# Difference products of a dynamic-programming table stacked to 128 rows, and meeting sums taken once per pair of waves

## The edit

The subtrahends of three of the four differences of a pair are copied by ScalarE to partitions 64 to 127 of the tile WS, and one product with a 128-row matrix (identity above, its negative below) replaces two products with 64 rows. The fourth difference (left, first row) stays as it was. The last wave, with one row, keeps the products of before. The meeting sums of waves 20 to 25 are taken for two waves at a time, after the odd one and ahead of the differences. The start of the walks comes from one float16 product with two rows instead of two float32 products with one row. The minima, scans and shuffles go on using partitions 0 to 63 of WS.

```diff
@@ -187,7 +187,7 @@
...
         DP = PT[0:HB, :, :, :].rearrange("p h c t -> p (h c t)")[:, 3 * SL:3 * SL + RW * W].rearrange("p (r n) -> p r n", r=RW)
-        WS = sb("WS", [HB, RW + 1, 1 + W + CB])
+        WS = sb("WS", [P, RW + 1, 1 + W + CB])
         MM = sb("MM", [HB, RW, NM * CB])
@@ -195,13 +195,14 @@
...
         NEG, FARI, NEGF = sb("NEG", [P, P], F16), sb("FARI", [P, P], F16), sb("NEGF", [HB, HB])
+        STK = sb("STK", [P, HB])
         SEL = sb("SEL", [P, 4 * NI], F16)
...
         CSQ = FT[:, :, :, :].rearrange("p w r i -> p (w r i)")[:, 0:D]
-        most, most_at, cif = sb("most", [1, 8]), sb("most_at", [1, 8], U32), sb("cif", [1, 1])
-        sgn = sb("sgn", [1, 2, P])
+        most, most_at, cif = sb("most", [1, 8]), sb("most_at", [1, 8], U32), sb("cif", [2, 1], F16)
+        sgn = sb("sgn", [2, P], F16)
         level, tiny = sb("level", [P, 1]), sb("tiny", [P, 1])
@@ -393,6 +394,8 @@
...
             step.link(G.tensor_scalar(NEGF[:, :], ident[0:HB, 0:HB], -1.0, None, ALU.mult))
+            step.link(G.tensor_copy(STK[0:HB, :], ident[0:HB, 0:HB]))
+            step.link(G.tensor_scalar(STK[HB:P, :], ident[HB:P, HB:P], -1.0, None, ALU.mult))
 
@@ -415,17 +418,18 @@
...
 
-            step.link(G.memset(sgn[:, 0, 0:HP], -4.0))
-            step.link(G.memset(sgn[:, 0, HP:P], 4.0))
-            step.link(G.memset(sgn[:, 1, 0:HP], float(4 * (SL - 1) + 1)))
-            step.link(G.memset(sgn[:, 1, HP:P], 1.0))
+            step.link(G.memset(sgn[:, 0:HP], float(4 * (SL - 1) + 1)))
+            step.link(G.memset(sgn[:, HP:P], 1.0))
+            step.link(G.memset(sgn[0:1, 0:HP], -4.0))
+            step.link(G.memset(sgn[0:1, HP:P], 4.0))
+            step.link(G.memset(cif[:, :], 1.0))
             step.link(G.memset(tiny[:, :], 1.0 / BIG))
...
             pool.wait_ge(kb_ok, 2)
-            step.link(G.memset(WS[:, :, 0:1 + CB], BIG))
+            step.link(G.memset(WS[0:HB, :, 0:1 + CB], BIG))
             step.link(G.memset(WS[0:1, 0, 0:1], 0.0))
@@ -642,9 +646,18 @@
...
 
+            def stacked(b):
+
+                at, nw, m = PAIRS[b][0] * CB, PAIRS[b][1] * CB, PAIRS[b][0] % NM * CB
+                act.wait_ge(sum_ok, PAIRS[b][0] + PAIRS[b][1])
+                copy(WS[HB:P, 0:RW, at + 1:at + 1 + nw], WS[0:HB, 0:RW, at:at + nw])
+                copy(WS[HB:P, RW, at:at + nw], MM[:, RW - 1, m:m + nw]).then_inc(stk_ok, 1)
+
             for w in range(NS):
...
                     act.wait_ge(c_walk, 1)
+                if w % 2 == 1:
+                    stacked(w // 2)
                 if w % 2 == 0 and w >= 2:
@@ -892,13 +905,13 @@
...
                 for r in range(RW if k + 1 < NS else 1):
-                    step.mark(V.tensor_tensor(m[:, r, :], WS[:, r, at:at + CB], WS[:, r, at + 1:at + 1 + CB], ALU.min))
+                    step.mark(V.tensor_tensor(m[:, r, :], WS[0:HB, r, at:at + CB], WS[0:HB, r, at + 1:at + 1 + CB], ALU.min))
                     step.wait()
...
                     cost = DP[:, r, at:at + CB] if k >= FIRST else fed(k, r)
-                    ins = V.tensor_tensor_scan(WS[:, r + 1, at + 1:at + 1 + CB], m[:, r, :], cost,
-                                               WS[:, r + 1, at:at + 1], ALU.min, ALU.add)
+                    ins = V.tensor_tensor_scan(WS[0:HB, r + 1, at + 1:at + 1 + CB], m[:, r, :], cost,
+                                               WS[0:HB, r + 1, at:at + 1], ALU.min, ALU.add)
                     if r < RW - 1 and k + 1 < NS:
@@ -909,7 +922,7 @@
...
                     dve.wait_ge(sum_ok, k + 1)
-                    step.link(V.stream_shuffle(WS[:, 0, at + CB + 1:at + 2 * CB + 1], WS[:, RW, at + 1:at + 1 + CB], down))
+                    step.link(V.stream_shuffle(WS[0:HB, 0, at + CB + 1:at + 2 * CB + 1], WS[0:HB, RW, at + 1:at + 1 + CB], down))
 
@@ -917,7 +930,7 @@
...
             step.link(V.max_index(most_at[:, :], most[:, :], PS[0:1, SUMB, 0:SL]))
-            V.tensor_copy(cif[:, :], most_at[:, 0:1]).then_inc(ci_ok, 1)
+            V.tensor_copy(cif[0:1, :], most_at[:, 0:1]).then_inc(ci_ok, 1)
             last_left(len(PAIRS) - 2)
@@ -1332,14 +1345,19 @@
...
                     pe.wait_ge(left_ok, b - 1)
-                for c, plus, minus in ((0, lambda r: WS[:, r, at + 1:at + 1 + nw], lambda r: WS[:, r, at:at + nw]),
-                                       (2 * CB, lambda r: WS[:, r + 1, at:at + nw], lambda r: MM[:, r, m:m + nw])):
-                    o = [PS[r * HB:(r + 1) * HB, DF[b], c:c + nw] for r in range(RW)]
-                    for r in range(RW if k + 1 < NS else 1):
-                        mm(o[r], ident[0:HB, 0:HB], plus(r), stop=False, skip_group_check=True)
-                    for r in range(RW if k + 1 < NS else 1):
-                        ins = mm(o[r], NEGF[:, :], minus(r), start=False, skip_group_check=True)
-                ins.then_inc(along_ok, 1)
+                ups, lefts = ([PS[r * HB:(r + 1) * HB, DF[b], c:c + nw] for r in range(RW)] for c in (0, 2 * CB))
+                one_row = k + 1 == NS
+                if one_row:
+                    mm(ups[0], ident[0:HB, 0:HB], WS[0:HB, 0, at + 1:at + 1 + nw], stop=False, skip_group_check=True)
+                    mm(ups[0], NEGF[:, :], WS[0:HB, 0, at:at + nw], start=False, skip_group_check=True)
+                else:
+                    pe.wait_ge(stk_ok, b + 1)
+                    for r in range(RW):
+                        mm(ups[r], STK[:, :], WS[:, r, at + 1:at + 1 + nw], skip_group_check=True)
+                mm(lefts[0], ident[0:HB, 0:HB], WS[0:HB, 1, at:at + nw], stop=False, skip_group_check=True)
+                if not one_row:
+                    mm(lefts[1], STK[:, :], WS[:, RW, at:at + nw], skip_group_check=True)
+                mm(lefts[0], NEGF[:, :], MM[:, 0, m:m + nw], start=False, skip_group_check=True).then_inc(along_ok, 1)
 
@@ -1351,24 +1369,26 @@
...
 
-            def meeting(w):
-
-                b = w - pf
-                at, lane = w * CB, NEGF[:, pf:pf + 1]
-                mm(PS[0:1, SUMB, (NB - 1 - b) * CB:(NB - b) * CB], lane, WS[:, rf + 1, at + CB:at:-1], start=False, skip_group_check=True)
-                return mm(PS[0:1, SUMB, b * CB:(b + 1) * CB], NEGF[:, 32 + pf:33 + pf], MM[:, 0, w % NM * CB:(w % NM + 1) * CB],
+            def meeting(w, n):
+
+                b, at, nw = w - pf, w * CB, n * CB
+                mm(PS[0:1, SUMB, (NB - n - b) * CB:(NB - b) * CB], NEGF[:, pf:pf + 1], WS[0:HB, rf + 1, at + nw:at:-1], start=False,
+                   skip_group_check=True)
+                return mm(PS[0:1, SUMB, b * CB:b * CB + nw], NEGF[:, 32 + pf:33 + pf], MM[:, 0, w % NM * CB:w % NM * CB + nw],
                           start=False, skip_group_check=True)
...
                     mm(PS[0:1, SUMB, 0:SL], idle[:, 0:1], idle[:, 0:SL], stop=False, skip_group_check=True)
-                if w >= pf:
-                    ins = meeting(w)
+                if w == pf:
+                    meeting(w, 1)
                 if w + 1 == NS:
-                    ins.then_inc(cd_ps, 1)
+                    meeting(w, 1).then_inc(cd_ps, 1)
                     steps_between(len(PAIRS) - 1)
                 if w % 2 == 1:
+                    if w > pf:
+                        meeting(w - 1, 2)
                     steps_between(w // 2)
@@ -1381,8 +1401,7 @@
...
             pe.wait_ge(ci_ok, 1)
-            mm(PS[:, 5, RF:RF + 1], sgn[:, 0, :], cif[:, :], stop=False)
-            mm(PS[:, 5, RF:RF + 1], sgn[:, 1, :], ones_f[0:1, 0:1], start=False).then_inc(came_ps, 1)
+            mm(PS[:, 5, RF:RF + 1], sgn[:, :], cif[:, :]).then_inc(came_ps, 1)
             for n in range(RF):
```

More of the change, by code:

```diff
@@ L258, in build @@
         rsub_ok, rexp_ok = map(sem, ("rsub_ok", "rexp_ok"))
-        (sum_ok, left_ok, f_ok, fT_ps, fT_sb, ws_ok, v_ps2, along_ok, sign_ok, cd_ps, ci_ok, came_ps,
+        (sum_ok, left_ok, f_ok, fT_ps, fT_sb, ws_ok, v_ps2, along_ok, sign_ok, cd_ps, stk_ok, ci_ok, came_ps,
          hit_ok, b_ps, bs_ok, bT_ps, pm_ok, e_ps) = map(sem, (
-             "sum_ok", "left_ok", "f_ok", "fT_ps", "fT_sb", "ws_ok", "v_ps2", "along_ok", "sign_ok", "cd_ps", "ci_ok", "came_ps", "hit_ok", "b_ps", "bs_ok", "bT_ps", "pm_ok", "e_ps"))
+             "sum_ok", "left_ok", "f_ok", "fT_ps", "fT_sb", "ws_ok", "v_ps2", "along_ok", "sign_ok", "cd_ps", "stk_ok", "ci_ok", "came_ps", "hit_ok", "b_ps", "bs_ok", "bT_ps", "pm_ok", "e_ps"))
         (on2_ok, oxT_ps, oxT_sb, oxh_ok, oxl_ok, lg_ps, w_lo, eg_ps, eu_ps, si_ok, ac_ok, y_ps, y_ok, st_out) = map(
```

## The computation

```python
D = sqrt(max(aa + bb - 2 * a @ b.T, 0))                  # 77 x 512
R[0] = cumsum(D[0])
R[i, j] = D[i, j] + min(R[i-1, j], R[i, j-1], R[i-1, j-1])
# from (76, 511) back to (0, 0): step to the least of diagonal, up, left (in this order for ties)
expanded[j] += a[i]                                      # for every (i, j) on the path
x = x + expanded
```

## The kernel as it stood

| | before |
|---|---|
| median of 3 runs | 176.36 us (175.85 to 182.62) |
| profiled execution | 176.11 us |
| its span on the slowest core | 174.4 us |
| TensorE matmul busy | 134.6 us (77%) |
| VectorE busy | 106.3 us (61%) |
| ScalarE busy | 44.8 us (26%) |
| GpSimd busy | 46.2 us (26%) |
| table waves, first to last minimum | 67.3 to 112.6 us |

### Its profile

How to read it: one execution, slowest core, us unless ns; L and a number is a source line. 1 busy time by engine, 2 the same in 40 slices (tenths; PEclk the granted TensorE clock), 3 DMA queues, 4 the chain that set the end, 5 groups by cost and what they waited for, 6 DMA issues and landing times.

```text
span 174.4 us, 2844 instructions; the slowest of 8 cores (170.2 to 174.4 us)
## 1 busy us (share of the span) xinstructions
PE 134.6 (77%) x1009; PEld 101.6 (58%) x1009; DVE 106.3 (61%) x416; ACT 44.8 (26%) x102; POOL 46.2 (26%) x106
## 2 busy tenths in 40 slices
PE   6726987896988778947999999997233348799993
PEld 2504875786977455725756767674112224599992
DVE  1587797421247556748988988825544444585553
ACT  4103471245463264311121212116000000222220
POOL 7699879999020301000000000005100001000000
PEclk9985599999999999975555555555555555879999
DMA  4779981000000000015000000000000000000001
GB/s 125 73 193 229 310 292 66 2 0 0 4 0 0 0 0 15 22 32 143 2 0 0 4 0 0 6 0 0 0 0 0 0 0 0 6 0 0 4 0 30
DMA packets 2534, 6.78 MB, mean 39 GB/s; under 512 B 494, under 2 KB 1752, under 8 KB 2264
## 3 DMA queue, kind: packets, MB, share of 16 engines
q1 hardware_dynamic: 2335, 6.28, 14.0%
q10 hardware_dynamic: 185, 0.32, 0.8%
HBM read 5.39 MB, written 1.21 MB: 38 GB/s over the span
## 4 chain that ended last, share of the span: by engine, by line
PE 57%; DVE 22%; DMA 9%; ACT 4%; issue 4%; SPq 1%; POOL 1%; POOLq 0%; DVEq 0%; ACTq 0%
PE PS L1029 53%; DVE hit L926 6%; DMA SM<-in_small_dram 5%; DVE WS L900 3%; DMA cost_skewed<-PT 3%; DVE MM L895 2%; ACT QT L487 1%; DMA PT<-cost_skewed 1%; DVE top L777 1%; PE PS L1133 1%; DVE K L715 1%; DVE qkw L703 1%; DVE bst L677 1%; PE PS L1066 1%; DVE XN L684 1%
## 5 line engine op out<-in xcount | busy, mean ns | idle before, releaser
L1029 PE MATMUL PS<-idle 128*128 128x512 bf16 (+1 forms) x54 | 20.2, 469 | 3.6 <-POOL idle L341 1.5
L1029 PE MATMUL PS<-WS,ident 64*64 64x128 f32 (+1 forms) x108 | 17.1, 405 | 3.7 <-DVE WS L900 2.9
L1029 PE MATMUL PS<-hs,blk 128*128 128x1 f16 x39 | 7.3, 187 | 14.2 <-DVE hit L926 14.2
L926 DVE SCALAR_TENSOR_TENSOR hit<-JH,PS,FT 128x16 f32<-128x16 f32 x39 | 10.1, 259 | 12.0 <-PE PS L1029 12.0
L900 DVE TENSOR_TENSOR_SCAN WS<-MM,WS,PT 64x64 f32<-64x64 f32 x43 | 14.8, 343 | 1.5
L473 POOL TENSOR_SCALAR XO<-X,AW 128x128 f32<-128x128 f32 x2 | 1.2, 611 | 53.3 <-DVE FX L881 53.3
L642 ACT ACTIVATE US<-PS,tiny 128x128 f16<-128x128 f32 (+1 forms) x14 | 5.1, 363 | 38.8 <-PE PS L1029 38.8
L1029 PEld LDWEIGHTS PS<-hs,blk 128*128 128x128 f16 x39 | 4.1, 105 | 17.4 <-DVE hit L926 17.4
L895 DVE TENSOR_TENSOR MM<-WS 64x64 f32<-64x64 f32 x53 | 11.3, 212 | 4.2 <-DMA PT<-cost_skewed 2.5
L1029 PEld LDWEIGHTS PS<-WS,ident 64*64 64x64 f32 x108 | 9.6, 202 | 5.7 <-DVE WS L900 4.4
L456 POOL TENSOR_SCALAR std<-mv 128x2 f32<-128x2 f32 x5 | 1.2, 232 | 43.0 <-DVE mv L680 43.0
(11 more groups left out here) (250 smaller groups left out, 311.0 us busy)
## 6 DMA issues: line engine op xcount, KB each, us to landing
MW<-in_moe_dram SPq DMA_DIRECT2D x1, 2048.0 KB, 13.3
MW<-in_moe_dram SPq DMA_DIRECT2D x1, 1028.0 KB, 14.5
cost_skewed<-W13L SPq DMA_DIRECT2D x2, 448.0 KB, 4.9
wi<-in_ffn_dram SPq DMA_DIRECT2D x1, 576.0 KB, 9.6
PT<-cost_skewed SPq DMA_DIRECT2D x1, 416.0 KB, 4.8
AW<-in_attn_dram ACTq DMA_DIRECT2D x1, 258.0 KB, 5.1
X<-in_x_dram SPq DMA_DIRECT2D x2, 128.0 KB, 3.8
CX<-in_ctx_dram SPq DMA_DIRECT2D x1, 243.5 KB, 4.9
```

Source lines behind the costliest of these rows:

```text
L926: V.scalar_tensor_tensor(hit[:, :, :], JH[:, :, :], came, bc(FT[:, i // RW:i // RW + NB, i % RW, i // RW].unsqueeze(2), [P, NB, 2]), ALU.i ...
L1029: return nc.tensor.matmul(o, l, r, start=start, stop=stop, **kw)
```

## Measured

Slower: a run takes 4.3% more time than it did.

| | before | after |
|---|---|---|
| median of 4 runs | 176.21 us | 183.31 us (182.31 to 184.97) |
| ratio to before | | 1.043, 95% interval 1.038 to 1.048 |
| profiled execution, its span | 176.11, 174.4 us | 184.97, 183.2 us |
| TensorE matmul records | 1009 | 916 |
| TensorE busy | 134.6 us | 145.0 us |

The kernel became 4.3% slower. Runs in which cores were granted less clock, or which lie clearly above the fastest of their kernel (one of the kernel before took 182.62 us), are left out of every ratio, so a ratio is not exactly the quotient of the medians. TensorE does 93 records less and is busy for 10.4 us more. From the first minimum of the waves to the first step of the walk it is 53.4 us before (120.7 less 67.3) and 61.3 us after; the lengthening lies between 7.7 and 8.5 us on every one of the eight cores.

What follows compares the result with a forecast made beforehand. VectorE was taken to set the pace until 98.9 us, then TensorE, whose backlog delays the maximum. Gains of 1.8 us there and 0.4 us at the walk's start sum to 2.2 us: 176.1 to 173.9 us, range 172.7 to 175.3.

Steps and rivals of the forecast that it cites:

- three of the eight products go away: Difference products of a pair of waves on TensorE: removing three, at most 0.25 us each, saves about 0.7 us.
- has room for the copies: ScalarE ahead of the products: it idles for 2.20 us, so two added copies, 0.37 us per 128-column pass, fit.
- the products start some 0.9 us after the wave: Start of a pair's difference products on TensorE: with copies and handovers, about 0.9 us after the wave.
- copies queued behind the signs: Slower case on ScalarE: delayed products make VectorE's scan wait 0.3 us in each of 13 pairs, about 178 us.
- TensorE needs some 2.7 us per pair: Pairs of waves with meeting sums: TensorE falls from 3.82 us to some 2.7 us, below VectorE's 3.28 us.
- the backlog goes: TensorE falls 2.2 us behind over four late pairs, idling VectorE 2.79 us before the maximum; this was to vanish.
- the maximum starts 1.8 us earlier: VectorE's maximum after the waves: it was to start at 115.1 us for 116.91, about 1.8 us earlier.
- Of the two meeting sums of a pair one goes: Late pairs on TensorE: one meeting fewer saves about 0.5 us, the other fills time in which TensorE would wait.
- The start of the walk: Products turning the position into the walk's start: 1.05 us becomes about 0.25 us, of which some 0.4 us counts.
- the walk and the experts only shift: Stages behind the start of the walk: they were to move in time only, with no gain of their own.

## Review

### Why the prediction was wrong

It forecast 173.9 us (172.7 to 175.3) and gave slower by over 2% a chance of 0.02. Measured were 183.31 us against 176.21 us, 4.3% slower.

**The main cause.** The five products that replace eight take longer than the eight: 2.47 us per pair of waves instead of 1.90. With the copies kept and only the eight products put back, the kernel took 177.44 us instead of 183.31, so undoing this alone takes back 5.9 of the 7.1 us. With all the copies taken away instead, the five products still took 2.45 us, and the stage from the first minimum to the walk stayed 4.6 us longer than before (58.0 against 53.4 us).

**The step that failed first: three of the eight products go away, which was priced at 2.00 us by eight, at most 0.25 us each, about 0.7 us in all.** Products cannot be priced by dividing. The kernel before gives them in twos, one per table row, with the same shape of 64 rows by 64 columns and their results in the two halves of the output partitions. Two such products run side by side in one turn of 0.43 us, and eight products are four turns: four times 0.43, and 0.19 at the next change of shape, is 1.91 us (measured: 1.90). The change leaves five products, of which only the first two run side by side; the others stand alone. That is again four turns, so nothing is saved. The identity product of the first row (64 rows) and the third stacked product (128 rows) that follows it write different halves too, and yet start 0.62 us apart, so different halves alone are not enough where the shapes differ. The run of the kernel before without two of its eight products confirms it: 1.90 us and 176.65 us, unchanged. The Trainium skill says the same of packing, on its page "TensorE: Matmul & The Clock Gate", section "Why this matters for your kernels": matmuls with small outputs that land in different column groups run concurrently. By that rule, the trace agrees: four records take the 0.62 us of two.

**What the prediction left out: the change of shape.** The changed kernel sets products of 128 rows and of 64 rows in turn, so that each of the four turns ends with a change. Each adds 0.19 us: 0.62 us per turn instead of 0.43, four times 0.62 being 2.48 us (measured: 2.47). The forecast had no term for it. The trace of the kernel before had it in sight, as 0.33 us of "issue" ahead of the weight load that follows the eight products in another shape; it lay inside the 2.00 us that were divided by eight. With the three stacked products in one row, so that the shape changes twice instead of four times, the products took 2.09 us, a pair of waves before the meeting sums come in (early pair) 3.61 instead of 3.98 us, and the kernel 180.54 us. The Trainium skill's page "TensorEngine Tiling (Array Packing)" has the rule under "Key Properties": "Mode switching requires drain". By that rule, the trace agrees, at 0.19 us a change with TensorE at 1.2 GHz (granted clock 0.50).

**ScalarE, idle for 2.20 us per pair, has room for the copies, and the products start some 0.9 us after the wave: failed.** It idles, but for the products, and its program has the signs of the pair before, made from that pair's finished differences, in front of the next copies. The wave ended at 98.83 us and its copies began at 99.98 us, right behind the signs, so the products started at 100.74 us, 1.91 us after the wave. Thus copies (0.62 us), products and signs close a loop that runs once per pair. The copies cost 0.44 us per early pair beside five products (3.98 against 3.54 us), and 0.14 us beside eight (3.42 against 3.28 us). The prediction had named copies queued behind the signs as the way to a slower kernel, at 0.3 us in each of 13 pairs less the gain at the end, 178 us. With eight products and the copies the kernel took 177.44 us, but that the numbers lie close is chance: the copies cost half as much per pair, and the gain of 2.2 us that was taken off was not there, since meeting sums and start together changed nothing. The loop was foreseen rightly; beside the five products it is the lesser cause.

**TensorE needs some 2.7 us per pair, less than VectorE's 3.28 us, and the backlog goes, so that the maximum starts 1.8 us earlier: failed.** Late pairs, those with meeting sums, took 4.60 us instead of 3.82, and the wait ahead of the maximum grew from 2.79 to 3.79 us. Counted from the first minimum, the maximum started after 58.1 us (126.17 less 68.1) instead of 49.6 us (116.91 less 67.3), 8.5 us later. Of the 0.78 us, 0.57 us are the products, and the rest is the moved meeting of the next paragraph.

**Of the two meeting sums of a pair one goes, worth 0.5 us, and the other fills time in which TensorE would wait: failed as well.** It was the meeting that went which had filled a wait, the one for the signs ahead of the codes, and the doubled one that is left (0.94 us) stands where nothing waits for signs. With the meetings and the start of the walk changed alone, a late pair took 4.03 us instead of 3.82 and the kernel 176.10 us, no difference to before.

**The start of the walk: right.** It went from 1.05 to 0.49 us with ScalarE's last copy of the ways out of PSUM ending last, a little more than the 0.4 us forecast. That the walk and the experts only shift was right too.

The sum for the stage from the first minimum to the first step of the walk: 53.4 us before, 0.2 for meetings and start together, 4.4 for the five products in their order, 3.3 for the copies in their loop, makes 61.3 us. Which part the products are given depends on what is taken away first (4.4 without copies, 6.1 with them), since each lengthens the loop that the other waits in.

### What to carry to other kernels

Before counting matmuls, count turns: see in the trace which of them start together, and whether those that a change removes leave a partner behind. Two small products side by side took the 0.43 us of one tall product that stands alone, without any copy to stack the operands. Stacking is not without use by this: two tall products side by side took one turn as well, so with all four differences stacked a pair of waves would have two turns of one shape, by estimate twice 0.43 us instead of 1.90. The fourth subtrahend would have to be copied as well, and no run here tried it. Keep products of one shape together, for every change from 64 to 128 rows or back cost a gap of 0.19 us, and when a small product is moved, look at which wait it had been filling.

### What was not expected of the hardware

- A float32 product of 64 columns of weights and 128 moving columns cost 0.43 us alone (the third of three stacked products in a row: 1.05 us less 0.62) and 0.43 us with a second one beside it (0.62 us and 0.62 us, where the shape changes behind it), at a granted clock of 0.50.
- A change between products of 64 and 128 rows added 0.19 us each time, and no idle time of the weight load (0.08 us from start to start) was seen between a float16 and a float32 product that both had 128 rows and 64 columns.
- A fill of the upper partitions by GpSimd (3.10 us for its larger part) in what looked like its free time moved the start of the waves to 67.8 to 70.6 us on the eight cores, against 64.6 to 68.1 us in the kernel after.
